# Chunks of 128 edges instead of 125 and a last group of 127 steps in a graph layer with scatter-mean

**Profiler page.** How to read it: one execution, slowest core, us unless ns; L and a number is a source line. 1 busy time by engine, 2 the same in 40 slices (tenths; PEclk the granted TensorE clock), 3 DMA queues, 4 the chain that set the end, 5 groups by cost and what they waited for, 6 DMA issues and landing times.

```text
span 743.1 us, 22025 instructions
## 1 busy us (share of the span) xinstructions
PE 676.8 (91%) x9226; PEld 648.1 (87%) x9226; DVE 683.6 (92%) x1293; ACT 602.8 (81%) x866; POOL 177.8 (24%) x111
## 2 busy tenths in 40 slices
PE   1235999999999999999999999999999999999992
PEld 1224999999999999999999999999999999999982
DVE  6999998999999989899999999999999999999945
ACT  5689888788888888888888888989888889888841
POOL 0100142322222222211232222313331323231111
PEclk9999999999999999999999999999999999999996
DMA  7552320011111111100020312221221122223121
GB/s 189 173 164 80 85 52 14 14 30 38 30 30 30 30 30 30 30 17 20 17 35 22 45 31 31 36 32 31 37 33 32 31 35 32 31 39 38 21 55 41
DMA packets 58479, 33.23 MB, mean 45 GB/s; under 512 B 24287, under 2 KB 54845, under 8 KB 58153
## 3 DMA queue, kind: packets, MB, share of 16 engines
q0 software_dynamic: 14512, 15.40, 11.0%
q1 hardware_dynamic: 43464, 15.83, 8.9%
q10 hardware_dynamic: 405, 0.60, 0.3%
HBM read 17.00 MB, written 16.37 MB: 45 GB/s over the span
## 4 chain that ended last, share of the span: by engine, by line
PE 88%; DVE 5%; ACT 4%; DMA 2%; issue 1%; SPq 0%; POOLq 0%; DVEq 0%
PE p_main L1143 53%; PE p_cnt L1133 28%; PE p_main L1152 2%; ACT h_f L574 1%; PE p_misc L1168 1%; DMA h_f<-in_dst 1%; DVE stats L739 1%; ACT slab L688 1%; PE p_misc L1161 1%; ACT h_hi L582 1%; DVE mv L742 0%; PE p_misc L1117 0%; PE p_misc L1120 0%; PE p_misc L1118 0%; DVE slab L815 0%
## 5 line engine op out<-in xcount | busy, mean ns | idle before, releaser
L688 ACT ACTIVATE slab<-p_cnt 128x980 f16<-128x980 f32 x473 | 462.9, 991 | 103.0 <-PE p_cnt L1133 97.3
L1143 PE MATMUL p_main<-slab,h_hi 128*128 128x240 f16 (+1 forms) x1960 | 423.9, 265 | 1.5 <-ACT slab L688 1.5
L1143 PE MATMUL p_main<-slab,h_lo 128*128 128x240 f16 (+1 forms) x1960 | 423.9, 265 | 0.0
L1133 PE MATMUL p_cnt<-oh_cell,oh_pairs 125*128 125x98 f16 x4730 | 289.5, 209 | 29.2 <-DVE oh_cell L999 19.8
L1133 PEld LDWEIGHTS p_cnt<-oh_cell,oh_pairs 125*128 125x128 fp8e4 x4730 | 259.9, 99 | 39.5 <-DVE oh_cell L999 21.8
L999 DVE TENSOR_TENSOR oh_cell<-iota_cell,tabs 125x1960 f16<-125x1960 f16 (+1 forms) x237 | 275.6, 1163 | 0.0
L996 DVE TENSOR_TENSOR oh_pairs<-high_oh,low_pairs 125x1280 uint16<-125x1280 uint16 (+1 forms) x237 | 190.9, 805 | 29.1 <-PE p_cnt L1133 27.5
L1143 PEld LDWEIGHTS p_main<-slab,h_hi 128*128 128x128 f16 x1960 | 191.6, 98 | 9.9 <-ACT slab L688 1.8
L1143 PEld LDWEIGHTS p_main<-slab,h_lo 128*128 128x128 f16 x1960 | 191.7, 98 | 8.1
L484 POOL DMA_INDIRECT edge_rows<-chunk_rows,chunk_of x38 | 91.5, 2407 | 253.7 <-ACT tabs L560 182.8
L492 POOL DMA_INDIRECT agg_rows<-rows,row_of x40 | 54.4, 1361 | 280.7 <-ACT rows L620 267.0
(11 more groups left out here) (152 smaller groups left out, 397.6 us busy)
## 6 DMA issues: line engine op xcount, KB each, us to landing
x_f<-in_x SPq DMA_DIRECT2D x4, 640.0 KB, 7.9
h_f<-agg_rows POOLq DMA_DIRECT2D x10, 256.0 KB, 4.7
chunk_rows<-slab SPq DMA_DIRECT2D x1, 2343.8 KB
out<-x_f SPq DMA_DIRECT2D x9, 256.0 KB, 2.6
out<-h_f POOLq DMA_DIRECT2D x9, 256.0 KB, 4.8
agg_rows<-zero_row SPq DMA_DIRECT2D x2, 1088.0 KB
slot_t<-slot_n SPq DMA_DIRECT2D x80, 0.5 KB, 2.8
deg_rows<-deg_scan SPq DMA_DIRECT2D x80, 0.5 KB, 2.2
```

The costliest lines, as they stand in the source:

```text
L688: act.activation(slab[:, par, :, u * PS * WIN:(u + 1) * PS * WIN].rearrange("p t (b c) -> p b t c", b=2), p_cnt[:, u % 2, :, 0:US * MC].re ...
L1133: mm = pe.matmul(o, oh_part[:, r, k, :], oh_cell[:, r, k, :].rearrange("p (t r) -> p t r", r=WIN), start=(s == 0), stop=(s == US - 1), ski ...
L1143: mm = pe.matmul(p_main[:, par, 0:cols], (h_hi, h_lo)[part][:, a, :], slab[:, par, a, 0:cols], start=(m == 0), stop=(m == 2 * NT - 1))
```

**Timings so far.**

| what | before |
|---|---|
| median of 3 runs | 744.6 us |
| the profiled execution's own time | 744.87 us |
| its span | 743.1 us |
| granted TensorE clock, mean | 0.992 |
| PE busy | 676.8 us (91%) |
| DVE busy | 683.6 us (92%) |
| ACT busy | 602.8 us (81%) |
| POOL busy | 177.8 us (24%) |
| L688 ACT, slab from counts, x473 | 462.9 us, 991 ns each |
| L1143 PE, products, x3920 | 423.9 us for each half of `h` |
| L1133 PE, counts, x4730 | 289.5 us, 209 ns each |
| L999 DVE, one-hot of cells, x237 | 275.6 us, 1163 ns each |
| L996 DVE, one-hot of rows, x237 | 190.9 us, 805 ns each |

**Reference program.**

```python
def layer(x, edge_index, W_msg, W_self, b_self, gamma, beta):
    src, dst = edge_index[0], edge_index[1]
    msg = jnp.einsum('ed,fd->ef', x[src], W_msg)
    agg = jax.ops.segment_sum(msg, dst, num_segments=N)
    deg = jax.ops.segment_sum(jnp.ones_like(dst, dtype=x.dtype), dst, num_segments=N)
    agg = agg / jnp.maximum(deg, 1.0)[:, None]
    out = jax.nn.relu(jnp.einsum('nd,fd->nf', x, W_self) + b_self + agg)
    mu, var = mean(out), mean((out - mu) ** 2)
    return (out - mu) * jax.lax.rsqrt(var + 1e-5) * gamma + beta

h = jnp.maximum(_layernorm(x), 0.0)
x = x + layer(h, (src, dst), ...)
```

**Patch.** The chunks become 128 edges long. The 200,000 edges fill 1,563 chunks, laid out as 98 partitions of 16 chunks; the end of the last partition is filled by two memsets, and the loads of `dst` and `src` are split into pieces of 96, one and one partition. There are 39 groups, 38 of 120 steps and a last one of 127, whose last slab part is copied bank by bank. Tiles that were sized by 120 steps are sized by 128. The pieces of the streamed batches sit at other places in the groups, and the batches, joins, loads and stores behind the last group come in another order. The last 98 products are cut around the row products of the group before at 24 instead of 49. The core of the diff:

```diff
-    EC = 125
-    NCH = E // EC
+    EC = 128
+    CI = 16
+    CP = -(-E // (CI * EC))
+    NCH = CP * CI
+    NCHR = -(-E // EC)
     WIN = 2
     NWIN = -(-N // WIN)
-    NSTEP = NCH + NWIN - 1
+    NSTEP = NCHR + NWIN - 1
     G = 120
-    NG = -(-NSTEP // G)
+    NG = NSTEP // G
+    GL = NSTEP - (NG - 1) * G
+    GM = 128
+    MG = NG + NG % 2
...
-    LP = -(-(NSTEP - (NG - 1) * G) // PS)
-    LG = LP * PS
-    CP = 100
-    CI = NCH // CP
+    LP = -(-GL // PS)
     CH = CI // 2
+    CE = CI * EC
+    LE = E - (CP - 1) * CE
+    CF = CP - 2
...
+    def steps_of(g):
+        return GL if g == NG - 1 else G
...
+    def edge_pieces(edges, place, a, b):
+        flat = place.rearrange("p i e -> p (i e)")
+        yield flat[0:CF, a:b], edges[0:CF * CE].rearrange("(p f) -> p f", f=CE)[:, a:b]
+        for p in range(CF, CP):
+            n = min(b, LE if p == CP - 1 else CE)
+            yield flat[p:p + 1, a:n], edges[p * CE + a:p * CE + n].rearrange("(p f) -> p f", p=1)
+    last_dst = dst[0:(CP - 1) * CE].rearrange("(p f) -> p f", f=CE)[:, CE - 1:CE]
...
+    def done_at(j):
+        return {STREAMED - 1: STREAMED + 1, STREAMED: STREAMED}.get(j, j + 1)
...
-                sp.dma_start(before_last[1:CP, :], chunk_dst[0:CP - 1, CI - 1:CI, EC - 1]).then_inc(before_landed, 16)
-            sp.dma_start(dst_in, chunk_dst).then_inc(dst_landed, 16)
+                sp.dma_start(before_last[1:CF + 1, :], last_dst[0:CF, :]).then_inc(before_landed, 16)
+            sp.wait_ge(edges_padded, 2)
+            for place, part in edge_pieces(dst, dst_in, 0, CE):
+                sp.dma_start(place, part).then_inc(dst_landed, 16)
+            sp.dma_start(before_last[CF + 1:CP, :], last_dst[CF:CP - 1, :]).then_inc(before_landed, 16)
             def load_x(b):
                 for p, t, part in node_tiles(x, b * BT, KB[b]):
                     sp.dma_start(x_f32[p, b * BT + t.start:b * BT + t.stop, :], part).then_inc(x_landed[b], 16)
             load_x(0)
             for h in range(2):
-                i = slice(h * CH, (h + 1) * CH)
-                sp.dma_start(src_in[:, i, :], chunk_src[:, i, :]).then_inc(src_landed[h], 16)
+                for place, part in edge_pieces(src, src_in, h * CH * EC, (h + 1) * CH * EC):
+                    sp.dma_start(place, part).then_inc(src_landed[h], 16)
...
-            for j in range(STREAMED, STREAMED + 2):
+            load_out(STREAMED)
+            store_out(STREAMED)
+            store_out(STREAMED - 1)
+            load_out(STREAMED + 1)
+            store_out(STREAMED + 1)
+            load_out(STREAMED + 2)
+            store_out(STREAMED + 2)
+            for j in range(STREAMED + 3, NOB):
                 load_out(j)
-            for j in range(NOB):
-                if j >= ADDED:
-                    store_out(j)
-                    if STREAMED + 2 <= j + 3 < NOB:
-                        load_out(j + 3)
+            for j in range(STREAMED + 3, NOB):
+                store_out(j)
...
                 for j in range(STREAMED):
                     if g == OB_GROUP[j] + 4:
                         add_rows(j)
-                    if g == OB_GROUP[j] + 7 and j < ADDED:
-                        add_out(j)
                 if g >= 3:
                     scatter(g - 3)
+                for j in range(ADDED):
+                    if g == OB_GROUP[j] + 6:
+                        add_out(j)
...
-                    act.activation(slab[:, par, :, u * PS * WIN:(u + 1) * PS * WIN].rearrange("p t (b c) -> p b t c", b=2),
-                                   p_cnt[:, u % 2, :, 0:US * MC].rearrange("p b (t c) -> p b t c", t=NT), ACT.Copy).then_inc(slab_written, 1)
+                    if (u + 1) * PS <= steps_of(g):
+                        act.activation(slab[:, par, :, u * PS * WIN:(u + 1) * PS * WIN].rearrange("p t (b c) -> p b t c", b=2),
+                                       p_cnt[:, u % 2, :, 0:US * MC].rearrange("p b (t c) -> p b t c", t=NT), ACT.Copy).then_inc(slab_written, 1)
+                    else:
+                        for b in range(2):
+                            c = u * PS * WIN + b * US * WIN
+                            n = min(US * WIN, steps_of(g) * WIN - c)
+                            last = act.activation(slab[:, par, :, c:c + n], p_cnt[:, u % 2, b, 0:US * MC].rearrange("p (t c) -> p t c", t=NT)[:, :, 0:n], ACT.Copy)
+                        last.then_inc(slab_written, 1)
...
-                    if u == (10 if pairs == PPG else 2) and g >= 2:
+                    if u == 10 and g >= 2:
                         scale_rows(g - 2)
...
-                        first = 4
-                        if g == OB_GROUP[j] + 4 and u == 1:
+                        if g == OB_GROUP[j] + 3 and u == 8:
                             relu_o(j)
-                        if g == OB_GROUP[j] + 4 and u == 8:
+                        if g == OB_GROUP[j] + 4 and u == 5:
                             out_std(j)
-                        if g == OB_GROUP[j] + 5 and pairs < PPG and u == 3:
-                            for i in range(out_batches[j][1]):
-                                out_ln(j, i)
-                        if g == OB_GROUP[j] + 5 and pairs == PPG and first <= u < first + out_batches[j][1]:
-                            out_ln(j, u - first)
-                    if pairs < PPG and u == 3:
+                        if g == OB_GROUP[j] + 5 and 2 <= u < 2 + out_batches[j][1]:
+                            out_ln(j, u - 2)
+                        if g == OB_GROUP[j] + 4 and g == NG - 1 and 9 <= u < 9 + out_batches[j][1]:
+                            out_ln(j, u - 9)
+                    if g == NG - 1 and u == 7:
                         out_std(STREAMED)
             for g in range(NG - 1):
                 group(g)
             group(NG - 1, LP)
+            scale_rows(NG - 2)
             out_std(STREAMED + 1)
-            scale_rows(NG - 2)
             out_std(STREAMED + 2)
-            scale_rows(NG - 1, LG)
+            scale_rows(NG - 1, GL)
...
+            v.memset(dst_in[CF:CP].rearrange("p i e -> p (i e)")[:, LE:CE], N).then_inc(edges_padded, 1)
+            v.memset(src_in[CF:CP].rearrange("p i e -> p (i e)")[:, LE:CE], 0).then_inc(edges_padded, 1)
...
-                    if b == 2:
-                        for j in range(STREAMED):
-                            if g == OB_GROUP[j] + 5:
-                                out_shifts(j)
-                            if g == OB_GROUP[j] + 6 and g < NG:
-                                scale_out(j)
-                    if b == 5:
-                        for j in range(STREAMED):
-                            if g == OB_GROUP[j] + 4:
-                                out_stats(j)
+                    for j in range(STREAMED):
+                        if b == 0 and g == OB_GROUP[j] + 6:
+                            scale_out(j)
+                        if b == 1 and g == OB_GROUP[j] + 5:
+                            out_shifts(j)
+                        if b == 2 and g == OB_GROUP[j] + 4:
+                            out_stats(j)
+                        if b == 6 and g == OB_GROUP[j] + 4:
+                            out_shifts(j)
...
-            group(NG - 1, LG)
+            group(NG - 1, GL)
...
-            v.wait_ge(xb_ready, 10)
-            for j in range(STREAMED):
-                if OB_GROUP[j] + 6 == NG:
-                    scale_out(j)
             last_add(STREAMED)
+            last_ln(STREAMED)
             max_deg(NG - 1)
-            last_ln(STREAMED)
+            scale_out(STREAMED - 1)
             invert_deg(NG - 1)
+            join(NG - 2)
             last_add(STREAMED + 1)
             last_ln(STREAMED + 1)
-            join(NG - 2)
             last_add(STREAMED + 2)
+            join(NG - 1, GL)
             last_ln(STREAMED + 2)
-            join(NG - 1, LG)
...
+                    inside = min(US, steps_of(g) - u * PS - b * US)
+                    for s in range(inside):
                         k = u % BP * PS + b * US + s
                         o = p_cnt[:, u % 2, b, 0:US * MC].rearrange("p (t s r) -> p t s r", s=US, r=WIN)[:, :, s, :]
                         mm = pe.matmul(o, oh_part[:, r, k, :], oh_cell[:, r, k, :].rearrange("p (t r) -> p t r", r=WIN),
-                                       start=(s == 0), stop=(s == US - 1), skip_group_check=True)
+                                       start=(s == 0), stop=(s == inside - 1), skip_group_check=True)
...
-            products(NG - 1, 0, NT, LG * WIN)
+            products(NG - 1, 0, NT // 2, GL * WIN)
             rows_of(NG - 2)
-            products(NG - 1, NT, 2 * NT, LG * WIN).then_inc(main_mm, 1)
-            rows_of(NG - 1, LG)
+            products(NG - 1, NT // 2, 2 * NT, GL * WIN).then_inc(main_mm, 1)
+            rows_of(NG - 1, GL)
```

(155 more changed lines are left out.)

67 lines of the change are left out of this document (28 added, 39 removed).

**Effect.** The edit cost 2.4% of the run time.

The changed kernel takes 763.0 us (median of 4 runs, 762.1 to 764.4) against 744.6 us: ratio 1.0245, 95% interval 1.0232 to 1.0257. It is 18 us slower; forecast were 733 us.

What follows compares the result with a forecast made beforehand. The prediction took TensorE to bound the kernel from the second group on, VectorE close behind. Removed work -12.7 us, tail -0.8 us and start +2.0 us gave -11.5 us: 744.6 to 733 us, range 727.5 to 738.5.

Steps and rivals of the forecast that it cites:

- The work removed from TensorE: Up to the end of the interleaved products: one full group, counts, a weights product and transposes fewer, 12.7 us saved.
- Where the interleaved products ended before: End of TensorE's interleaved products, taken as 714.24 us in the old kernel and forecast near 701.5 us.
- the forecast tail of 28.1 us: From the end of the interleaved products to the kernel's end: 28.1 us against an old 28.9 us, gaining 0.8 us.
- The last scatter: In the tail after the last products: about 1.2 us added for the join and scatter of 127 steps.
- The pieces of the output batches: Shifted streamed work inside the groups, a risk only if VectorE waits; it has 4.1 us free in 180.
- The order behind the last group: After the last products: the old 11.7 us plus 3.4 us, as two batches instead of one hang on the last scatter.
- The start: Destination load, 7.57 us on the chain, cut in three and waiting for two fills: 2 us lost.
- The sum: Whole kernel: -12.7 - 0.8 + 2.0 = -11.5 us, taking 744.6 us to 733.1 us.
- The strongest way to the other side: VectorE waits inside groups, 0.4 us lost in each of 38, about 748 us; slower by over 0.2% got 0.04.

**Why the prediction was wrong.**

Forecast were 733 us and a gain of 11.5 us; measured were 763.0 us, 18 us slower. Main cause: the last group has 127 steps, so its gather and its scatter have 127 rows, and 127 is prime. While the kernel waited for that gather the mean busy share of the 16 DMA engines was 0.06, what one busy engine gives, and the cost in other runs followed the divisors of the row count: eight gathers in the middle of the kernel cost 76.4 us with 127 rows, 34.5 us with 122 = 2 x 61 and 1.9 us with 126 = 9 x 14. With 128 rows in these two DMAs and nothing else of weight changed the kernel took 746.2 us, 16.8 us less, of the 18.4 us that were lost.

Step by step:

- **The work removed from TensorE, 12.7 us: right.** TensorE runs one full group less. With the row count and the place of the ReLU mended the kernel took 742.0 us, 2.7 us below the 744.7 us of the kernel before in the same series; so the shorter work is really there. In that kernel the interleaved products ended at 711.6 us, 8.9 us earlier than before the change; without the 2.5 us of waiting and the some 1.5 us at the lower clock in its last group they would have ended 12.9 us earlier. The rest of the gain goes to the longer tail.
- **Where the interleaved products ended before, 714.24 us: misread, 6.3 us.** 714.24 us is where the chain of waits leaves TensorE, for ScalarE's row scaling. The last group of the old kernel had two more slices of products after that; TensorE was busy to 720.5 us. The chain's step off TensorE, and the last of these products among TensorE's own instructions:

```profile
714.24 0.47 PE p_main L1152 x4
...
714.73 0.62 ACT rows L620 x2
```

```profile
720.36 0.27 PE L1143 MATMUL p_main<-slab,h_lo 128*128 128x240 f16 x1
```

The tail that starts there was 22.6 us long and not 28.9 us, so the forecast tail of 28.1 us was a loss of 5.5 us and no gain of 0.8 us. A chain shows where the path runs, not when an engine is done.
- **The gather of the last group: missing from the sum, 10.7 us.** It took 13.1 us to land instead of about 4, the accumulation behind it in the same queue 11.0 us instead of 5, and ScalarE's ReLU waited for that. TensorE idled for 8.2 us, and the granted clock fell to 0.50 in the wait; the counts and products behind it took 5.5 us instead of 3.1 us, 2.5 us more.
- **The last scatter, part of 1.2 us allowed for 127 steps: mis-sized, about 5 us.** It took 8.2 us, against 2.3 us for the 50 rows of before.
- **The pieces of the output batches that run between the groups, moved to earlier places and weighed only as a risk to VectorE: the wrong engine, 5.8 us.** The ReLU of such a batch, half a group earlier, comes before the accumulation has landed in eight batches out of ten; ScalarE waits for some 2 us each time, and TensorE loses 5.8 us in all. With 128 rows in the last group these waits of TensorE were 3.8 us, and putting the ReLU back took the time from 746.2 to 742.0 us.
- **The order behind the last group: too optimistic, 1.9 us.** The last join waited in VectorE's order behind an output batch whose load landed late, by 738.43 us instead of 736.5 us, when the products were done. This is read from the trace and was not tried by itself.
- **The start, 2.0 us: too much.** 0.35 us were lost at the loads in the changed kernel's trace; with the row count and the ReLU mended, VectorE went on at 8.57 us, ahead of the 8.94 us of before, so even this loss may be none of the change's.
- **The sum.** 733.0 + 6.3 + 10.7 + 5 + 5.8 + 1.9 - 1.7 = 761.0 us. The 2 us up to 763.0 are small differences: scaling and issue before the last scatter, 0.6 us; the last products, 0.3 us; and 0.9 us by which the median lies over the profiled execution.
- **The strongest way to the other side** named a streamed piece that waits inside a group, in 38 groups, on VectorE. The loss came from two DMAs of 127 rows and from the ReLUs of nine batches, on ScalarE.

The rival theory, that the earlier ReLU alone had done it, fell: putting only the ReLU back left 755.5 us, since the accumulation behind the 127-row gather took 11.3 us there too and TensorE still waited for 4.7 us.

**What to carry to other kernels.**

When a change alters the number of rows of a DMA, look for the largest divisor of the new number up to 16: 127 rows (divisor 1) took 13.1 us to gather, against 3.9 us for 128 rows (16) and a median of 4.2 us for the gathers of 120 rows (15), and padding by one unused row gave back 16.8 us. A slow DMA also delays the ones behind it in its queue, so look for who waits for those. And before a sum starts at "here this engine is done", read the end from the engine's own instructions and not from the chain of waits.

**What the runs showed of the hardware.**

- Eight gathers in the middle of the kernel, made 127 rows long with seven rows that nobody reads, cost 76.4 us; 122 rows cost 34.5 us and 126 rows 1.9 us, each against the same kernel with 120 rows there (746.2 us). All three figures are from one run each, single runs of the kernel with 120 rows there differ by 3 us, and those with 122 and 126 rows are from another chip. At 127 rows the DMA share fell to 0.06 or 0.07, about one engine's worth of 16, for the last 4 us or so of each wait.
- The accumulation of 256 KB behind such a gather lands late too. The DMA share was 0.62 to 0.64 for the first part of the wait in the changed kernel, so gather and accumulation together kept more than one engine busy, and 0.06 at its end; that the accumulation lands only when the gather's single engine is through fits this and was not seen by itself. It landed after 4.6 us behind a gather of 128 or 120 rows, 7.3 us behind 122 rows, 11.1 us behind 127 rows (medians).
- After TensorE's idle stretch of 8.2 us, from 663.7 to 671.9 us, the granted clock was 0.50, and ten counts took 1.00 us instead of 0.45 us.
- Chunks of 128 edges instead of 125 cost nothing in the matmuls: ten counts took 0.45 us in both kernels.
- GpSimd's own instruction is longer with 127 rows: 3.32 us for the last gather against 2.02 us with 128 rows, and 2.57 us for the last scatter against 1.01 us. This is part of the late landings; no run tells its cause.
